# Softmax pair ends in pieces on VectorE with 32x32 transpositions, and guard and rstd on GpSimd, in a four-layer hybrid

## The diff under test

- The pair end is cut. "ge" still copies the two context banks, each with its own count, and then transposes the denominator bank in 32x32 blocks instead of copying it. The rest is six pieces ("gp") that the plan sets after fills of the next pair: inversion of one value per row (128x16), eight 32x16 copies, two transpositions that read one column 32 times, and two multiplications.
- The guard's square root and the rstd move from ScalarE (logarithm and exponential) to GpSimd (power).
- A cycle's two score tiles are issued one by one, with the fill between them; a second fill follows only where over 1.5 of credit is left, and a group's last matmul is not left alone.

```diff
+    def piece(self, n=1, upto=None):
+        while self.ends and n > 0 and (upto is None or self.ends[0][0] in upto):
+            g, i = self.ends.pop(0)
+            if i == NEND - 1:
+                self.count("cx", ("cx", g.L, g.h, g.p))
+            self.step("gp", g, i)
+            n -= 1
 
     def advance(self):
...
@@ -300,7 +312,9 @@
                     return
                 if it.kind == "Q" and k < early:
                     return
-                a1 = it.n if must else min(it.n, ai + max(1, int(credit / it.w + 0.999)))
+                a1 = it.n if must else min(it.n, ai + max(1, int(credit / it.w + 0.5)))
+                if it.n - a1 == 1:
+                    a1 = it.n
                 P.atoms(it, ai, a1)
                 credit -= (a1 - ai) * it.w
...
-                P.count("cx", ("cx", L, h, c.g.p))
-                P.step("gn", c.g)
+                P.ends += [(c.g, i) for i in range(NEND)]
 
         for k, c in enumerate(cyc):
-            P.step("S", c)
-            P.step("E", c)
-            if any(m for _, _, m, _ in c.tiles):
-                for (_, _, m, ti) in c.tiles:
-                    if m:
-                        P.count("mk", ("mk", ti))
-                P.step("mk", c)
             rate = 0.0
             for k2 in range(k, len(cyc)):
                 need = wleft[k2] - done_w
                 if need > 0:
                     rate = max(rate, need / (k2 - k + 1))
             credit = min(credit, 0.0) + rate
-            half = credit / 2
-            credit = half
+            P.step("S", c, 0)
+            P.step("E", c, 0)
             fill(k, False)
+            P.piece()
+            if len(c.tiles) > 1:
+                P.step("S", c, 1)
+                P.step("E", c, 1)
+            if any(m for _, _, m, _ in c.tiles):
+                for (_, _, m, ti) in c.tiles:
+                    if m:
+                        P.count("mk", ("mk", ti))
+                P.step("mk", c)
             if k > 0:
                 close(cyc[k - 1])
-            credit += half
-            fill(k, False)
+            if credit > 1.5:
+                fill(k, False)
+            P.piece()
             while qi < len(queue) and queue[qi][1] <= k:
                 fill(k, True)
             P.advance()
         close(cyc[-1])
+        P.piece(99)
         while qi < len(queue):
...
                     c = st[1]
                     g = c.g
                     if c.tk == 0:
-                        t.wait_ge(vGE, g.gi - 1)
                         t.wait_ge(vFE, max(at[("v", "V", g.L, m, j)]
                                            for m in range(g.n) for j in range(2)))
                     va = VT[:, c.tk * 1024 + g.p * 128:c.tk * 1024 + (g.p + 1) * 128]
                     for (cl, s, msk, ti) in c.tiles:
+                        if c.tk == 0:
+                            t.wait_ge(vGE, 3 * (g.gi - 1) - 2 + cl)
                         t.wait_ge(aEX, ti)
...
                 elif st[0] == "D":
                     for c in st[1]:
                         g = c.g
+                        if c.tk == 0:
+                            t.wait_ge(vGE, 3 * (g.gi - 1))
                         for (cl, s, _, ti) in c.tiles:
                             r = RING[(ti - 1) % NRING]
                             lastk = c.tk == g.n - 1 - (4 if (g.L == "a" and cl == 0) else 0)
                             for hd in range(2):
-                                q0 = 64 * cl + 32 * hd
+                                q0 = 64 * hd + 32 * cl
                                 ins = mm(DENB[q0:q0 + 32, s:CH], ONES[:, 0:32],
...
-                elif st[0] == "neg":
-                    _, L, h, p = st
-                    sc = ASCALE if L == "a" else 1.0
-                    gi = at[("att", L, h, p)]
-                    col = (gi - 1) % 16
-                    s.wait_ge(vFE, at[("v", "NQ", L, h, p)])
-                    s_.activation(NEGC[:, col:col + 1], KMX[:, 16 + col:17 + col], AF.Ln).then_inc(aSF, 1)
-                    nself[0] += 1
-                    s.wait_ge(aSF, nself[0])
-                    s_.activation(NEGC[:, col:col + 1], NEGC[:, col:col + 1], AF.Exp,
-                                  scale=0.5).then_inc(aSF, 1)
-                    nself[0] += 1
-                    s.wait_ge(aSF, nself[0])
-                    s_.mul(NEGC[:, col:col + 1], NEGC[:, col:col + 1], -sc).then_inc(aNG, 1)
-                elif st[0] == "rs":
-                    _, L, tt = st
-                    s.wait_ge(vLN, at[("ln1", L, tt)])
-                    s_.activation(RSD[tt % 2][:, 0:1], MV[tt % 2][:, 1:2], AF.Ln,
-                                  bias=EPSC).then_inc(aSF, 1)
-                    nself[0] += 1
-                    s.wait_ge(aSF, nself[0])
-                    s_.activation(RSD[tt % 2][:, 1:2], RSD[tt % 2][:, 0:1], AF.Exp,
-                                  scale=-0.5).then_inc(aRS, 1)
+                    cl, q0, _, ti = c.tiles[i]
+                    s.wait_ge(sSC, ti)
+                    if ti > NRING:
+                        o = at[("tile", ti - NRING)]
...
                     ins.then_inc(vFE, 1)
                 elif st[0] == "ge":
                     g, c = st[1], st[2]
-                    v.wait_ge(vCX, at[("cx", g.L, g.h, g.p)] - 1)
+                    if g.gi > 1:
+                        v.wait_ge(vCX, g.gi - 1)
                     v.wait_ge(sPV, c.pv)
+                    v_.tensor_copy(PVF[0], PVB[0]).then_inc(vGE, 1)
+                    v_.tensor_copy(PVF[1], PVB[1]).then_inc(vGE, 1)
                     v.wait_ge(sDN, c.dn)
-                    v_.tensor_copy(PVF[0], PVB[0])
-                    v_.tensor_copy(PVF[1], PVB[1])
-                    v_.tensor_copy(DN, DENB).then_inc(vGE, 1)
-                elif st[0] == "gn":
-                    g = st[1]
-                    v.wait_ge(vGE, g.gi)
-                    chain(v_.reciprocal(DN, DN))
-                    join()
-                    for cl in range(2):
+                    v_.transpose(DT, DENB).then_inc(vGE, 1)
+                elif st[0] == "gp":
+                    g, i = st[1:]
+                    if i == 0:
+                        v.wait_ge(vGE, 3 * g.gi)
+                        chain(v_.reciprocal(RR[:], DT.rearrange("p (b j) -> p b j", j=32)[:, :, 0]))
+                    elif i == 1:
+                        join()
                         for q in range(4):
-                            q0 = 64 * cl + 32 * (q // 2)
-                            ins = v_.tensor_copy(RB[cl][32 * q:32 * q + 32, :], DN[q0:q0 + 32, :])
-                    chain(ins)
-                    join()
-                    if g.L in FFN and g.h == 0 and g.p == 0:
-
-                        for tt in (13, 14, 15):
-                            v.wait_ge(dXS[tt % 3], dv[("xs", "a" if g.L == "f1" else "b", tt)])
-                    for cl in range(2):
+                            for cl in range(2):
+                                f = 32 * (2 * (q // 2) + cl)
+                                ins = v_.tensor_copy(R16[32 * q:32 * q + 32, 16 * cl:16 * cl + 16],
+                                                     RR[f:f + 32, :])
+                        chain(ins)
+                    elif i in (2, 3):
+                        join()
+                        cl = i - 2
+                        chain(v_.transpose(
+                            RB[cl].rearrange("p (b j) -> p b j", j=32),
+                            R16[:, 16 * cl:16 * cl + 16].unsqueeze(2).broadcast_to([128, 16, 32])))
+                    else:
+                        cl = i - 4
+                        join()
+                        if i == 4 and g.L in FFN and g.h == 0 and g.p == 0:
+                            for tt in (13, 14, 15):
+                                v.wait_ge(dXS[tt % 3], dv[("xs", "a" if g.L == "f1" else "b", tt)])
                         ins = v_.tensor_mul(ctx(g.L, g.p, g.h * 1024 + cl * CH, CH), PVF[cl], RB[cl])
-                    ins.then_inc(vCX, 1)
+                        if i == 5:
+                            ins.then_inc(vCX, 1)
                 elif st[0] == "ln1":
                     _, L, tt = st
...
@@ -1297,6 +1316,29 @@
                         g.wait_ge(sFL, P.norms[nid - 2].f)
                     o = (nid % 2) * 1024 + i * CH
                     g_.tensor_mul(SQ[:, o:o + CH], src, src).then_inc(gSQ, 1)
+                elif st[0] == "neg":
+                    _, L, h, p = st
+                    sc = ASCALE if L == "a" else 1.0
+                    gi = at[("att", L, h, p)]
+                    col = (gi - 1) % 16
+                    g.wait_ge(vFE, at[("v", "NQ", L, h, p)])
+                    if gi > 16:
+                        g.wait_ge(aEX, ends[gi - 16])
+                    g_.tensor_tensor(GSC[:, 0:1], KMX[:, 16 + col:17 + col], PWC[:, 0:1],
+                                     ALU.pow).then_inc(gSF, 1)
+                    nself[0] += 1
+                    g.wait_ge(gSF, nself[0])
```

(82 more changed lines are left out.)

## The computation

```python
x = x + attn_a(layernorm(x))   # causal softmax(q k^T / 8) v, then o_proj
x = x + ffn(layernorm(x))      # q,k,v,o = x W^T + U S V x (gated);  softmax(q k^T) v
x = x + attn_b(layernorm(x))   # scan of v, times q, layernorm, silu gate, Wo
x = x + ffn(layernorm(x))
```

## Where the time went without the edit

| what | value |
|---|---|
| time, median of 3 runs | 3354.38 us (3338.26 to 3525.51) |
| span of the profiled execution, slowest core | 3336.3 us (cores 3320.5 to 3336.3) |
| PE busy | 2322.1 us (70%) |
| DVE busy | 1314.8 us (39%) |
| ACT busy | 1512.1 us (45%) |
| POOL busy | 396.6 us (12%) |
| chain that ended last, by engine | PE 46%, DVE 26%, issue 12%, ACT 9% |
| mean granted TensorE clock, core 3 | 0.879 |

### Profiler output for the unedited kernel

One profiled execution on the slowest core, in us unless ns is written; L12 is line 12 of the kernel. 1 busy time (PEld: TensorE's weight loads), 2 busy tenths in 40 slices (PEclk: granted clock), 3 DMA queues, 4 the chain that ended last, 5 costly groups with the idle time before them and its releaser, 6 DMA issues.

```text
span 3336.3 us, 39243 instructions; the slowest of 8 cores (3320.5 to 3336.3 us)
## 1 busy us (share of the span) xinstructions
PE 2322.1 (70%) x13448; PEld 725.8 (22%) x13448; DVE 1314.8 (39%) x1994; ACT 1512.1 (45%) x1726; POOL 396.6 (12%) x423
## 2 busy tenths in 40 slices
PE   3655677767587767767766679775877676766676
PEld 1211211112232111111111234332311111111112
DVE  3344433235643242333323447666423323233232
ACT  0232246654105656666765322110066565766752
POOL 0232122211001101100001210000011010000022
PEclk9887888989888988888889889887988897899988
DMA  4100030002510000001101461114100000101013
GB/s 103 38 13 13 26 63 13 14 7 76 167 62 28 13 21 19 13 16 39 57 1 45 90 150 39 44 45 157 48 26 20 20 13 20 29 23 54 1 57 127
DMA packets 48528, 151.08 MB, mean 45 GB/s; under 512 B 6608, under 2 KB 6736, under 8 KB 48080
## 3 DMA queue, kind: packets, MB, share of 16 engines
q1 hardware_dynamic: 36000, 125.49, 11.0%
q0 software_dynamic: 12336, 23.07, 4.6%
HBM read 138.06 MB, written 33.55 MB: 51 GB/s over the span
## 4 chain that ended last, share of the span: by engine, by line
PE 46%; DVE 26%; issue 12%; ACT 9%; DMA 4%; POOL 2%; DVEq 1%; ACTq 0%; SPq 0%; POOLq 0%
ACT MISC L953 8%; PE psx L894 6%; PE psd L876 6%; PE psx L807 6%; DVE MISC L1146 5%; DVE MISC L1141 5%; PE psx L811 4%; PE psx L907 4%; PE psx L829 3%; PE psd L802 3%; PE psx L837 3%; PE psx L802 3%; PE psd L837 2%; DVE STT L1164 2%; PE psx L815 2%
## 5 line engine op out<-in xcount | busy, mean ns | idle before, releaser
L953 ACT ACTIVATE MISC<-psd,NEGC 128x1024 bf16<-128x1024 f32 (+3 forms) x1344 | 1375.0, 1083 | 875.7 <-PE psd L878 874.0
L876 PE MATMUL psd<-MISC,KT 64*128 64x512 bf16 (+3 forms) x1344 | 464.6, 396 | 120.2 <-ACT MISC L953 114.4
L894 PE MATMUL psx<-MISC,VT 128*64 128x512 bf16 (+3 forms) x1344 | 446.7, 412 | 38.5 <-POOL MISC L1305 20.5
L878 PE MATMUL psd<-MISC,KT 64*128 64x512 bf16 (+3 forms) x1344 | 470.0, 400 | 0.0
L896 PE MATMUL psx<-MISC,VT 128*64 128x512 bf16 (+3 forms) x1344 | 448.3, 413 | 0.0
L807 PE MATMUL psx<-XB,MISC 128*128 128x512 bf16 x480 | 157.8, 413 | 138.9 <-DVE MISC L1092 122.9
L811 PE MATMUL psx<-XB,MISC 128*128 128x512 bf16 x480 | 167.1, 415 | 95.8 <-DVE MISC L1061 76.5
L1299 POOL TENSOR_TENSOR MISC<-MISC 128x512 bf16<-128x512 bf16 x96 | 99.7, 1038 | 1083.0 <-DVE MISC L1061 864.9
L907 PE MATMUL psx<-MISC,ONESs 128*32 128x512 bf16 (+3 forms) x2688 | 225.6, 399 | 0.0
L1299 POOL TENSOR_TENSOR MISC<-KT 128x512 bf16<-128x512 bf16 x96 | 99.6, 1038 | 1009.6 <-DVE KT L1054 846.8
L876 PEld LDWEIGHTS psd<-MISC,KT 64*128 64x128 bf16 x1344 | 102.5, 94 | 459.2 <-issue 450.8
(11 more groups left out here) (176 smaller groups left out, 2710.7 us busy)
## 6 DMA issues: line engine op xcount, KB each, us to landing
Xs<-XA SPq DMA_DIRECT2D x32, 512.0 KB, 2.9
MISC<-fWq SPq DMA_DIRECT2D x32, 512.0 KB, 3.5
XB<-Xs SPq DMA_DIRECT2D x32, 512.0 KB, 4.0
XB<-xin SPq DMA_DIRECT2D x16, 512.0 KB, 3.4
XA<-xin SPq DMA_DIRECT2D x16, 512.0 KB, 4.0
MISC<-fWk SPq DMA_DIRECT2D x16, 512.0 KB, 3.4
MISC<-fWo SPq DMA_DIRECT2D x16, 512.0 KB, 3.4
Xs<-XB SPq DMA_DIRECT2D x16, 512.0 KB, 2.9
```

The lines of the kernel that those rows point to most:

```text
L876: mm(pd[:, s:CH], ks[0:64, :], q[0:64, cl * CH + s:(cl + 1) * CH], start=True, stop=True, tile_position=(0, 0))
L878: mm(pd[:, CH + s:2 * CH], ks[64:128, :], q[64:128, cl * CH + s:(cl + 1) * CH], start=True, stop=True, tile_position=(64, 0)).then_inc(sSC, 1)
L894: mm(PVB[cl][0:64, s:CH], va[:, 0:64], r[:, s:CH], start=(c.tk == 0), stop=lastk, tile_position=(0, 0))
L953: s_.activation(r, pd, AF.Exp, bias=NEGC[:, col:col + 1], scale=sc).then_inc(aEX, 1)
```

## Forecast, written ahead of the run

The prediction took VectorE's serial stretch at every attention pair end as the bound. From 3345 us, gains of 384 us (stall), 70 us (clock) and 20 us (guard and rstd) gave about 2870 us; it predicted 2880 us, between 2760 and 3030 us.

## Timing with the edit

New time over old: 0.8295, so faster.

The changed kernel takes 2789.39 us (median), against 3349.07 us. The ratio is 0.8295, 95% interval 0.8229 to 0.8362: faster by 17%, some 555 us.

A forecast was written before the change was run, and what follows sets the result against it.

The forecast's parts named there:

- Of about 11 us lost at each pair end 2 to 3.5 us were to stay: VectorE's serial stretch at attention pair ends: most of the wait goes, 48 x 8 is 384 us gained.
- Short operations and cutting: Attention pair ends: three bank-sized operations, six pieces between evictions; no piece holds an eviction much over 1.3 us.
- The clock: TensorE after each pair-end stall: the slow start shrinks with shorter idle stretches, 1.5 us per pair, 70 us.
- Guard and rstd off ScalarE, 20 us: ScalarE's queue, idle 307.7 us before the guard's first step: mostly follows from other idling, so 20 us gained.
- The feared way to slower: GpSimd's power operations delay exponentials and normalised tiles: 12 us on 48 pairs and 64 tiles adds 1340 us; slower 0.02.
- Larger, less often split projection pieces are worth nothing or a few us either way: Projection matmuls issued between attention's other work: larger, less often split pieces change the time by nothing or a few us.

## Review

### Why the prediction was right in outcome and short in its sum

The main cause of the 555 us is the pair end on VectorE. Before, a chain of about 10 us (bank copies, a large inversion, eight copies to spread it, two multiplications) stood there ahead of what TensorE needed next, mostly one eviction, 48 times, and TensorE stood still for 3.6 to 13.0 us each time, 415 us in all. Put into the old kernel alone, the new pair end brought these stalls down to 79 us and the time by 390 us. The second cause is the new order of the work inside a cycle, 155 to 170 us. The prediction named the first cause and passed over the second.

The time, 2789 us, lies in its range of 2760 to 3030 us, and with the pair end alone (2950 us) it would have lain there too. That the forecast of 2880 us came as near as 91 us is in part luck: its terms came to 474 us, of which those for the pair end were 50 to 65 us too large, and one that it put at nothing brought 155 us or more. Point by point:

- **Of about 11 us lost at each pair end 2 to 3.5 us were to stay, a gain of 48 x 8 = 384 us, and 70 us were to come from the clock.** Together 454 us; 390 us measured alone, and 405 us on top of the new order (3185 us with the order alone, 2780 us with both and the guard left on ScalarE). The mechanism held: in the first half of f1 TensorE waited 1.55 us at the pair end in place of 10.28 us. The sum was 50 to 65 us too large because one pair end of f1 stood for all 48: the stall was 8.6 us in the mean and not 11, and 1.6 us of it stayed, less than forecast. So 7.0 us of stall went per pair and 8.1 us in all, clock included, where the prediction had 8 and 9.5. In the first half of f1 a pair gained 10.5 us by the pair end alone, the first five of its second half 7 to 11 us (47 to 51 us before, 39 to 42 us with the new pair end), and the first five of the first half of layer a mostly 4 to 8 us (34 to 35 us before).
- **Short operations and cutting were counted as one term.** They are two of like size. With the new operations issued in one block behind the bank copies the kernel takes 2990 us: 195 us better than with the old pair end in the same order (3185 us; the engine of guard and rstd differs too, which is worth some 10 us, and the context banks come free one by one, where the wait for the last copy was 11.3 us in the whole kernel before), and 205 us worse than with the pieces set between the evictions (2786 us).
- **The clock.** The estimate of 1.5 us a pair, 70 us in all, was of the right size. TensorE's busy time fell by 73 us for the same 13448 matmuls (2322.1 to 2249.0 us on the cores shown, with the new order too), and in f1 by 3 us a pair. Before, in one pair end, the granted clock was at or near 0.50, the lower of its two levels (1.2 GHz), for 12.4 us, as windows of the kernel before show (PE busy first, granted clock third from the end):

```profile
1290.00:1296.00 6.00, 3.95 (x30) 1.47 (x30) 2.44 (x5) 3.98 (x7) 0.00 (x0) 1.00 0.10 18
...
1301.00:1307.80 6.80, 0.00 (x0) 0.00 (x0) 6.42 (x12) 0.00 (x0) 0.00 (x0) 0.50 0.00 0
1307.80:1311.00 3.20, 3.14 (x10) 0.59 (x12) 0.00 (x0) 0.00 (x0) 0.00 (x0) 0.50 0.57 164
1311.00:1313.40 2.40, 2.40 (x10) 0.32 (x6) 0.00 (x0) 1.87 (x2) 0.00 (x0) 0.54 0.00 0
1313.50:1320.00 6.50, 6.03 (x46) 1.46 (x44) 0.75 (x1) 4.39 (x5) 1.04 (x1) 1.00 0.00 0
```

  The stall of 10 us thus went on costing for some 5.6 us of half-speed work (1307.8 to 1313.4 us), which at the full clock would have taken an estimated half, 2.8 us (the same two projection matmuls took 1.01 us there and 0.59 us later). After, the clock is 1.00 through a pair end of f1, and the 524 matmuls of two f1 pairs were busy for 77.1 us, not 83.2 us. The Trainium skill's page "TensorE: Matmul & The Clock Gate", section "What's actually happening", says that the array's clock is gated to half its 2.4 GHz when the engine has been idle; this trace agrees, with 0.50 in the idle stretch and for the 5.6 us of work right behind it, and 1.00 before and after.
- **Guard and rstd off ScalarE, 20 us.** Worth about half of that: 2780 us with both on ScalarE and 2786 us with both on GpSimd can't be told apart, and the traces show a gain of some 10 us at the entry to f1 alone (213 to 218 us with both on ScalarE, 204 to 209 us on GpSimd). Before, ScalarE stood idle for 307.7 us ahead of the guard's first step, some 186 us of it at the entries to f1 and f2, where the first projections are not ready; after the move two waits of the exponential at the same places hold 183.5 us. The feared way to slower, several us for each power on GpSimd, did not come: a power took 0.58 to 0.60 us.
- **"Larger, less often split projection pieces are worth nothing or a few us either way."** This step failed. The new order of the work in a cycle gives 155 us in the old kernel and 170 us beside the new pair end. Of the latter, 152 us hang on the rule for the projection matmuls between the others (one larger turn in a cycle in place of two halves, with a new rounding and no last matmul left alone): with the old rule put back alone the kernel took 2938 us. Issuing the two score tiles of a cycle one by one in place of together is worth 30 us (2816 us with them together). The prediction looked at the waits of 10 us and passed over those of half a microsecond. All projection groups share one PSUM bank, so the next group's first matmul waits for the eviction unless other matmuls stand between. With one larger turn the next group starts a cycle later, and the wait is hidden: TensorE's waits for VectorE in the attention layers sum to 237 us with the old rule and 138 us with the new one.

What stays open: how the 152 us of the rule split between the one large turn, the rounding and the merged last matmul, since they were undone together, and what makes up the 53 us of them that are not waits for VectorE. The 30 us of the score tiles are traced in part: with both together TensorE waited 150.8 us for the exponentials, one by one 53.0 us, and why only 30 of these 98 us show in the time is not shown.

### What to carry to other kernels

When one engine both evicts PSUM and finishes a stage, look for the eviction that stands behind the finish: its price is up to the length of everything ahead of it in program order (a chain of 10 us cost a stall of 8.6 us in the mean here), plus slow matmuls while the clock recovers. Shorten that block and cut it too, with its pieces behind evictions; here each was worth about 200 us. Where a producer has one PSUM bank to fill, try one large turn per round with other matmuls after it in place of two small ones (152 us here, with the rounding changed along with it), and count half-microsecond waits by how often they come. Read the stall at several of the places where it comes before multiplying it: the one in f1 was longer than the mean.

### What the hardware showed

- A 32x32 block transposition of a 128x512 f32 tile costs what a copy costs: 0.706 us from PSUM and 0.707 us from SBUF, where the source reads one column 32 times; the copy took 0.690 us, from PSUM. So reading one value 32 times made nothing slower that shows here; no run transposes from SBUF without it.
- The inversion is dear per element on VectorE: 3.353 us for 512 elements per row, against 0.69 us for a copy of the same shape out of PSUM; with 16 per row it took 0.247 us. The Trainium skill's page "VectorE: DVE Perf Modes", section "First, the fixed hardware budget", says that the reciprocal is an iterated division rather than a single step; the factor of 4.9 here agrees in kind.
- The eight 32x16 copies kept 0.205 us each though they move 16 elements per row, and the 32x512 ones took 0.420 us: with 32 times fewer elements an operation took about half as long, so many small operations stay dear.
- On one value per row GpSimd's power took 0.581 to 0.598 us, one of ScalarE's steps for the same guard 0.204 us and the logarithm of rstd 0.296 us.
